# Sorted experts: the rows of a tile are fetched through an inverse table, where they were scattered to their slots

**Trace summary.** One profiled execution on the slowest core, in us unless ns is written; L12 is line 12 of the kernel. 1 busy time (PEld: TensorE's weight loads), 2 busy tenths in 40 slices (PEclk: granted clock), 3 DMA queues, 4 the chain that ended last, 5 costly groups with the idle time before them and its releaser, 6 DMA issues. The chain is left out here.

```text
span 2042.9 us, 30304 instructions
## 1 busy us (share of the span) xinstructions
PE 1702.0 (83%) x10409; PEld 798.9 (39%) x10409; DVE 1304.7 (64%) x3493; ACT 991.7 (49%) x1656; POOL 129.1 (6%) x236
## 2 busy tenths in 40 slices
PE   4489999999787497899999978847999999971897
PEld 3222322223323333677777432322222322240565
DVE  2589989894592367556665663346898989732233
ACT  4357766676434433343334122333676767731342
POOL 0200000001000000000000000020000000005232
PEclk8689999999798589999999977976899999975898
DMA  3311111002000304000000000022111110124202
GB/s 113 84 53 35 43 38 52 33 22 68 5 0 1 99 0 142 3 1 1 1 1 1 0 1 1 0 77 58 37 43 43 43 43 23 39 76 128 71 22 79
DMA packets 63724, 80.73 MB, mean 40 GB/s; under 512 B 13600, under 2 KB 44760, under 8 KB 63272
## 3 DMA queue, kind: packets, MB, share of 16 engines
q1 hardware_dynamic: 60440, 72.57, 11.5%
q0 software_dynamic: 2272, 4.69, 0.7%
q10 hardware_dynamic: 864, 1.57, 0.3%
HBM read 45.54 MB, written 35.59 MB: 40 GB/s over the span
## 5 line engine op out<-in xcount | busy, mean ns | idle before, releaser
L375 ACT ACTIVATE att_probs<-att_s 128x1024 f32<-128x1024 f32 (+3 forms) x640 | 538.8, 899 | 304.2 <-PE att_s L413 194.3
L335 DVE TENSOR_REDUCE att_pmax<-att_p 128x1 f32<-128x512 f32 x768 | 484.3, 683 | 61.0 <-PE att_p L400 56.4
L400 PE MATMUL att_p<-kb,qb 64*128 64x512 bf16 (+3 forms) x1280 | 358.4, 379 | 46.6 <-DVE att_pmax L335 25.5
L432 PE MATMUL att_acc<-att_probs,vb 128*9 128x512 f32 (+3 forms) x2560 | 322.5, 559 | 0.0
L413 PE MATMUL att_s<-qb,kb 64*128 64x512 bf16 (+3 forms) x1280 | 273.5, 372 | 34.1 <-DMA qb<-att_turned 29.3
L334 DVE CUSTOM_DVE_ANT_0 att_masked<-att_p,consts 128x128 bf16<-128x128 f32 (+3 forms) x512 | 232.2, 484 | 42.3 <-PE att_p L400 41.1
L400 PEld LDWEIGHTS att_p<-kb,qb 64*128 64x128 bf16 x1280 | 97.4, 95 | 412.6 <-DVE att_pmax L335 227.9
L1134 ACT ACTIVATE moa_probs<-moa_s_ps,moa_negmax 128x512 f32<-128x512 f32 x128 | 87.8, 696 | 201.2 <-DVE moa_negmax L1104 201.2
L1075 PE MATMUL moa_acc<-moa_turned,values 128*128 128x128 f32 x1024 | 142.2, 282 | 4.7 <-DVE moa_turned L1094 3.0
L1053 PE MATMUL moa_s_ps<-keys,queries 128*128 128x512 f32 (+3 forms) x352 | 126.0, 482 | 14.7 <-PEq L946 12.9
L1075 PEld LDWEIGHTS moa_acc<-moa_turned,values 128*128 128x128 f32 x1024 | 124.0, 191 | 31.1 <-DVE moa_turned L1094 25.3
(11 more groups left out here) (253 smaller groups left out, 2210.0 us busy)
## 6 DMA issues: line engine op xcount, KB each, us to landing
o_parts<-att_o_sb SPq DMA_DIRECT2D x62, 256.0 KB, 2.4
band<-near_band SPq DMA_DIRECT2D x8, 512.0 KB, 4.0
exp_w_sb<-in_L_ffn_w SPq DMA_DIRECT2D x4, 1024.0 KB, 8.3
att_strips<-o_parts SPq DMA_DIRECT2D x12, 256.0 KB, 3.6
near<-band SPq DMA_DIRECT2D x16, 192.0 KB, 3.7
kb<-k_rows SPq DMA_DIRECT2D x28, 96.0 KB
qb<-q_rows SPq DMA_DIRECT2D x28, 96.0 KB
slot_rows<-in_empty_rows SPq DMA_DIRECT2D x1, 2535.0 KB, 10.3
```

The costliest lines, as they stand in the source:

```text
L335: else: dve.tensor_reduce(place, p1[:, bank, 0:w], AX.X, ALU.max).then_inc(s_free, 1)
L375: act.activation(probs[:, x%N_PROBS, :, 0:w], s2[:, x%2, :, 0:w], ACT.Exp).then_inc(s_exp, 1)
L400: mm = pe.matmul(p1[:, bank, 0:w], qb[head(h), u, i*P:(i+1)*P], kb[head(h), u, k0:k0+w], start=True, stop=True)
L432: mm = pe.matmul(acc[strip:strip+HD+1, f:QB], vb[:, 2*n+h, t, :], probs[:, e%N_PROBS, h, 0:w], start=(t == 0 or (t == 1 and b > 0)), stop= ...
```

**Old kernel.**

| what | value |
|---|---|
| median of three runs | 2044.01 us |
| the profiled execution, its own time | 2044.72 us |
| its span in the profile | 2042.9 us |
| granted TensorE clock, mean over the span | 0.883 |
| busy: TensorE, VectorE, ScalarE, GpSimd | 1702.0, 1304.7, 991.7, 129.1 us |
| the experts' part in the span | 1832.7 to 2042.9 us |
| the 32 scatters of L1327, mean of one | 962 ns, 30.8 us busy |
| the 39 scatters of L1331, mean of one | 957 ns, 37.3 us busy |
| a bf16 product 64x128 by 128x128 elsewhere in the kernel (L417), mean of one; its weight load | 221 ns; 96 ns |

**Task.**

```python
# inputs: [2048, 128]; E = 8, TOPK = 2, D = 128, F = 512
gate_logits = inputs @ gate_kernel
weights, selected = jax.lax.top_k(gate_logits, TOPK)
weights = softmax(weights)
sort_idx = jnp.argsort(jnp.ravel(selected))
sorted_hidden = jnp.take(jnp.repeat(inputs, TOPK, axis=0), sort_idx, axis=0)
expert = jnp.repeat(jnp.arange(E), group_sizes)
layer_1 = sorted_hidden @ w0[expert]          # 128 -> 512
layer_2 = sorted_hidden @ w1[expert]          # 128 -> 512
layer_3 = (silu(layer_1) * layer_2) @ wo[expert]   # 512 -> 128
unsort = jnp.take(layer_3, jnp.argsort(sort_idx), axis=0)
out = jnp.sum((unsort * jnp.ravel(weights)[:, None]).reshape(-1, TOPK, D), axis=1)
```

**Change tried.** The token rows, each twice (once for each choice, with its gate weight), are stored by one DMA of SyncE in token order to `choice_rows`; it is issued between the two halves of the weight loads and waits for the rows. The row of choice i is row i, and behind the 4096 rows lie rows of zeros for the empty slots. VectorE works out from the slot numbers, with one-hot tiles in bf16, what TensorE sums with 32 products to an inverse table: for every slot the row that belongs in it (`sender`). GpSimd fetches the rows tile by tile with an indirect DMA through this table, five tiles ahead, and scatters the results through the same table. The comparison that gives each tile's expert moves behind the one-hot tiles.

```diff
 sync:
+                if half:
+                    sp.wait_ge(s_copy, 2 * NB + 1)
+                    sp.dma_start(choice_rows[0:2 * S, :].rearrange("(t p k) c -> p t (k c)", p=P, k=2),
+                                 token_rows[:, :, :, :].rearrange("p t k c -> p t (k c)")).then_inc(s_table, 16)
                 ...
-            sp.wait_ge(s_sent, 16 * COLS)
-            for g, (first, last) in enumerate(ROW_GROUPS):
-                sp.dma_start(rows[:, first:last, :], slot_rows[first * P:last * P, :].rearrange("(j p) c -> p j c", p=P)).then_inc(s_rows[g], 16)
 gpsimd:
+            def gather(j):
+                if j >= N_ROW_SIGNALS: pool.wait_ge(s_rows[j % N_ROW_SIGNALS], 16 * (j // N_ROW_SIGNALS))
+                pool.indirect_dma_start(rows[:, j, :], None, choice_rows, bass.IndirectOffsetOnAxis(sender[:, j:j + 1], 0)).then_inc(s_rows[j % N_ROW_SIGNALS], 16)
             pool.wait_ge(s_cleared, 16)
-            pool.wait_ge(s_copy, 2 * NB + 1)
-            pool.wait_ge(s_slot, 1)
-            for k in range(2):
-                for t in range(NT):
-                    pool.indirect_dma_start(slot_rows, bass.IndirectOffsetOnAxis(slot[:, k * NT + t:k * NT + t + 1], 0),
-                                            token_rows[:, k, t, :], None).then_inc(s_sent, 16)
+            pool.wait_ge(s_table, 16)
+            pool.wait_ge(s_sender, 1)
+            for j in range(GATHERS_AHEAD): gather(j)
             for j in range(SLOT_TILES):
+                if j + GATHERS_AHEAD < SLOT_TILES: gather(j + GATHERS_AHEAD)
                 pool.wait_ge(s_result, j + 1)
-                pool.indirect_dma_start(out_rows, bass.IndirectOffsetOnAxis(rows[:, j, D + 1:D + 2].bitcast(U32), 0),
+                pool.indirect_dma_start(out_rows, bass.IndirectOffsetOnAxis(sender[:, j:j + 1], 0),
                                         result[:, j % 4, :], None).then_inc(s_out[j % 4], 16)
 tensor:
+            for i in range(COLS):
+                if i % NT == 0: pe.wait_ge(s_at, i // NT + 1)
+                mm = pe.matmul(o_ps[:, 1, 0:80], at_place[:, i, :], sends[:, i, :, :].rearrange("p a j -> p (a j)"), start=(i == 0), stop=(i == COLS - 1))
+            mm.then_inc(s_map, 1)
             pe.wait_ge(s_expert, 1)
             ...
-                if j == ROW_GROUPS[group_of[j]][0]: pe.wait_ge(s_rows[group_of[j]], 16)
+                pe.wait_ge(s_rows[j % N_ROW_SIGNALS], 16 * (j // N_ROW_SIGNALS + 1))
             ...
-            pe.wait_ge(s_slot, 1)
             pe.wait_ge(s_w, 16 * 12)
+            pe.wait_ge(s_sender, 1)
 vector (the slots' numbers in slot_f as before):
-            dve.tensor_copy(slot[:, :], slot_f[:, :]).then_inc(s_slot, 1)
+            dve.tensor_tensor(value[:, :], c.choice_no[:, :], slot_f[:, :], ALU.subtract)
+            link(dve.tensor_copy(slot[:, :], slot_f[:, :]))
+            dve.tensor_scalar(within[:, :], slot[:, :], P - 1, None, ALU.bitwise_and)
+            link(dve.tensor_scalar(tile_of[:, :], slot[:, :], 7, None, ALU.logical_shift_right))
+            dve.tensor_copy(place[:, 0, :], within[:, :])
+            dve.tensor_copy(place[:, 1, :], tile_of[:, :])
+            link(dve.tensor_copy(value_parts[:, 0, :], value[:, :]))
+            link(dve.tensor_tensor(value_parts[:, 1, :], value[:, :], value_parts[:, 0, :], ALU.subtract))
+            for k in range(2):
+                cols, many = slice(k * NT, (k + 1) * NT), NT
+                link(dve.tensor_tensor(at_tile[:, cols, :], c.counting_bf[:, 0:40].unsqueeze(1).to_broadcast([P, many, 40]),
+                                       place[:, 1, cols].unsqueeze(2).to_broadcast([P, many, 40]), ALU.is_equal))
+                for part in range(2):
+                    ins = dve.tensor_tensor(sends[:, cols, part, :], at_tile[:, cols, :],
+                                            value_parts[:, part, cols].unsqueeze(2).to_broadcast([P, many, 40]), ALU.mult)
+                link(ins)
+                dve.tensor_tensor(at_place[:, cols, :], c.counting_bf[:, :].unsqueeze(1).to_broadcast([P, many, P]),
+                                  place[:, 0, cols].unsqueeze(2).to_broadcast([P, many, P]), ALU.is_equal).then_inc(s_at, 1)
+            (tile_reached, tile_f and tile_expert: moved here, from before the offsets)
+            dve.wait_ge(s_map, 1)
+            link(dve.tensor_tensor(sent_f[:, :], c.own_no[:, :], o_ps[:, 1, 0:40], ALU.add))
+            link(dve.tensor_tensor(sent_f[:, :], sent_f[:, :], o_ps[:, 1, 40:80], ALU.add))
+            dve.tensor_copy(sender[:, :], sent_f[:, :]).then_inc(s_sender, 1)
```

More of the change, by code:

```diff
@@ L1255, with swiglu_experts @@
 SLOT_TILES = 2 * S // P + 7
-ROW = D + 2
-ROW_GROUPS = [(0, 1), (1, 3), (3, 7), (7, 15), (15, 23), (23, 31), (31, 39)]
-def swiglu_experts(nc, tag, c, src, gate_w, token_ids, slot_rows, s_cleared, out_rows, w0, w1, wo, gain, x, out, s_store):
+ROW = D + 1
+GATHERS_AHEAD = 5
+N_ROW_SIGNALS = 8
+def swiglu_experts(nc, tag, c, src, gate_w, choice_rows, s_cleared, out_rows, w0, w1, wo, gain, x, out, s_store):
     E = 8
@@ L1279, in swiglu_experts @@
         tile_f = sb("tile_f", [P, 40]); tile_expert = sb("tile_expert", [P, 40], mybir.dt.int32)
-        offset = sb("offset", [P, COLS, E]); slot_f = sb("slot_f", [P, COLS]); slot = sb("slot", [P, COLS], U32)
-        token_rows = sb("token_rows", [P, 2, NT, ROW])
+        offset = sb("offset", [P, COLS, E]); slot_f = sb("slot_f", [P, COLS]); slot = sb("slot", [P, COLS], mybir.dt.int32); within = sb("within", [P, COLS], mybir.dt.int32); tile_of = sb("tile_of", [P, COLS], mybir.dt.int32)
+        place = sb("place", [P, 2, COLS], BF16); value = sb("value", [P, COLS]); value_parts = sb("value_parts", [P, 2, COLS], BF16)
+        at_place = sb("at_place", [P, COLS, P], BF16); at_tile = sb("at_tile", [P, COLS, 40], BF16); sends = sb("sends", [P, COLS, 2, 40], BF16)
+        sent_f = sb("sent_f", [P, 40]); sender = sb("sender", [P, 40], U32)
+        token_rows = sb("token_rows", [P, NT, 2, ROW])
         rows = sb("rows", [P, SLOT_TILES, ROW])
@@ L1288, in swiglu_experts @@
         s_turn = sem("tokens_turned"); s_copy = sem("token_rows_copied"); s_hot = sem("choices_ready"); s_rank = sem("ranks_ready"); s_sum = sem("sums_ready")
-        s_slot = sem("slots_ready"); s_expert = sem("tile_experts_ready"); s_sent = sem("rows_sent")
-        s_rows = [sem(f"rows_loaded{g}") for g in range(len(ROW_GROUPS))]
+        s_at = sem("choices_placed"); s_map = sem("map_summed"); s_sender = sem("senders_ready"); s_expert = sem("tile_experts_ready"); s_table = sem("choice_rows_stored")
+        s_rows = [sem(f"rows_gathered{i}") for i in range(N_ROW_SIGNALS)]
         s_xt_ps = sem("tile_turned"); s_xt = sem("tile_copied"); s_ht_ps = sem("hidden_turned"); s_ht = sem("hidden_copied"); s_a = sem("a_ready"); s_b = sem("b_ready")
@@ L1295, in swiglu_experts @@
         s_both = sem("results_added"); s_last = sem("results_turned"); s_x = sem("x_ready")
-        group_of = {j: g for g, (first, last) in enumerate(ROW_GROUPS) for j in range(first, last)}
         sent = lambda i, j: 16 * len(range(i, j, 4))
@@ L1403, in copy @@
                 for k in range(2):
-                    act.activation(token_rows[:, k, 4 * b:4 * b + 4, 0:D], turn_ps[:, b % 2, :].rearrange("p (t d) -> p t d", d=D), ACT.Copy).then_inc(s_copy, 1)
+                    act.activation(token_rows[:, 4 * b:4 * b + 4, k, 0:D], turn_ps[:, b % 2, :].rearrange("p (t d) -> p t d", d=D), ACT.Copy).then_inc(s_copy, 1)
             copy(0)
@@ L1440, in _ @@
             link(dve.memset(tiles_of[:, :, 0:4], 0.0))
-            dve.tensor_copy(token_rows[:, :, :, D + 1].bitcast(U32), token_ids)
             dve.wait_ge(s_logit, 1)
@@ L1459, in _ @@
             link(dve.tensor_tensor(gate[:, 1, :], ratio[:, :], gate[:, 0, :], ALU.mult))
-            dve.tensor_copy(token_rows[:, :, :, D], gate[:, :, :]).then_inc(s_copy, 1)
+            dve.tensor_copy(token_rows[:, :, :, D].rearrange("p t k -> p k t"), gate[:, :, :]).then_inc(s_copy, 1)
             dve.wait_ge(s_hot, 1)
@@ L1481, in _ @@
             ends = tiles_of[:, at, 4:4 + E]
-            dve.tensor_tensor(tile_reached[:, :, :], c.tile_no[:, :].unsqueeze(2).to_broadcast([P, 40, E - 1]),
-                              ends[:, 0:E - 1].unsqueeze(1).to_broadcast([P, 40, E - 1]), ALU.is_ge)
             link(dve.tensor_tensor(counted[:, :], ends, counted[:, :], ALU.subtract))
-            dve.tensor_reduce(tile_f[:, :], tile_reached[:, :, :], AX.X, ALU.add)
             link(dve.tensor_scalar(counted[:, :], counted[:, :], float(P), None, ALU.mult))
-            dve.tensor_copy(tile_expert[:, :], tile_f[:, :]).then_inc(s_expert, 1)
             link(dve.tensor_tensor(offset[:, :, :], prefix[:, now, PAD:PAD + COLS, :], count, ALU.subtract))
@@ L1493, in _ @@
             link(dve.tensor_reduce(slot_f[:, :], offset[:, :, :], AX.X, ALU.add))
-            dve.tensor_copy(slot[:, :], slot_f[:, :]).then_inc(s_slot, 1)
```

(38 more changed lines are left out.)

**Outcome.** New time over old: 0.9866, so faster.

| | before | after |
|---|---|---|
| first set of runs, median of five each | 2047.32 us | 2024.61 us |
| ratio, 95% interval | | 0.9866 (0.984 to 0.9893) |
| second set, the changed kernel once more, ratio | | 0.9833 (0.9792 to 0.9873) |
| profiled execution, its own span | 2042.9 us | 2013.7 us |
| start of the experts' part | 1832.7 us | 1832.8 us |

The change is faster, by 1.3% in the first set and 1.7% in the second. One of the five runs of the first set was slow, the profiled one: a stage far ahead of the change (1100 to 1300 us) had a granted clock of 0.64 where it was 0.89 before, so the ratio leaves it out and the profile shown here is that of the second set. The first profile gives nearly the same durations inside the experts' part: the first turn 36.6 us after the part's start, where the table has 36.1, and 145.0 us from there to the end.

What follows compares the result with a forecast made beforehand. GpSimd's serial scatters were taken to bound the stretch before the first tile. From slot_f at 1852.8, 1.6 + 9.6 + 2.5 + 0.7 + 0.9 + 2.4 + 0.3 gave a first turn near 1870.8 us; forecast 2016.5 us, range 2008 to 2026.

Steps and rivals of the forecast that it cites:

- one-hot tiles: VectorE, before the first turn: per half three of 640 columns (2.5 us) and one of 2048 (2.3 us), 9.6 us.
- GpSimd's issue bounds the stretch before the first tile: Between slots and first turn, TensorE idle 44.6 us behind 32 scatters, one each 1.27 us; the change removes them.
- slot_f ready: Slot numbers on VectorE, start of the new chain: 0.8 us earlier, at 1852.8 us, as the experts' comparison moved.
- small operations: VectorE operations behind slot_f: about 0.2 us each, like the cast of 32 columns, 1.6 us in all.
- last 16 products: TensorE products that end the inverse table, before the first turn: an estimated 2.5 us.
- sums: Sums with PSUM after the last products, before GpSimd starts the first gather: 0.7 us.
- GpSimd's start: GpSimd starts 0.9 us after its number is ready, as before the change.
- the first gather and the turn: End of the chain: the first gather lands 2.4 us after GpSimd starts, then 0.3 us to the first turn.
- the f32 comparison of 280 columns: Price basis for VectorE's one-hot tiles: 0.45 us for 280 columns, giving about 0.16 us plus 1 ns a column.
- the weights, delayed by the store of the rows: Weight loads before the first turn: second half starts near 1847, 5.2 MB at 270 GB/s, done about 1866 us, barely hidden.
- The strongest way to the other side: In the loop, gather plus scatter overrun the tile: 4.0 us each, 31 us lost, 2048 us; chance of slower 0.04.

**Why the prediction was right.**

The main cause: 32 indirect DMAs, issued by GpSimd one behind the other at 1.26 us each with TensorE idle, and the load back behind them, stood before the first tile. The change puts a chain of 12.7 us on VectorE and TensorE, which works out the inverse table, and one gather in their place, and lets the other 38 gathers go out beside the tiles. The first tile's turn comes 36.1 us after the start of the experts' part where it came after 65.7, 29.6 us earlier, and from there to the end nothing is faster. With half of the scatters taken out of the kernel before, the first tile came 20.2 us earlier, 16 times 1.26 us. With all 39 gathers of the changed kernel put ahead of its first tile, it came 48.1 us later, of which 47.6 are the issue of 38 gathers at 1.25 us, and the kernel was slower than before the change (2065.6 us against 2052.9 in the same set of runs, ratio 1.0085 with 1.0054 to 1.0115). Scattering and fetching cost nearly the same to issue; what gains is where they stand.

Point by point:

- That GpSimd's issue bounds the stretch before the first tile, with a scatter each 1.27 us: right. The new order moves the first turn by 29.6 us and leaves the rest in place, the loop with the tail within 0.4 us and, in the two executions compared, the stages ahead within 0.1.
- The sum, term by term in us, forecast against measured: slot_f ready at 1852.8 against 1852.4; small operations 1.6 against 1.3; one-hot tiles 9.6 against 9.4; last 16 products 2.5 against 1.3; sums 0.7 against 0.6; GpSimd's start 0.9 against 0.9; the first gather and the turn 2.7 against 2.8. The first turn was forecast at 1870.8 us and came at 1868.8. The one term that was clearly mis-sized is the products: the last 16 products of 80 columns were put at 2.5 us, 0.16 each, an estimate for which the prediction names no row, and they take 1.25 us together, 0.08 each. The small operations, eight at 0.2 us, partly overlap. The one-hot tiles' 9.6 us is a little more than the prediction's own price of 0.16 us plus 1 ns a column makes of them, 9.2 us.
- That a one-hot tile in bf16 costs as much a column as the f32 comparison of 280 columns: right. 2048 columns took 2.29 us and 640 took 0.82, where the 280 in f32 had taken 0.45. By the Trainium skill, page "VectorE: DVE Perf Modes", section "The perf-mode tier table (the rule you actually need)", a `tensor_tensor` of 2048 elements takes 2293 ns in the plain mode and 1224 ns in the doubled mode of 16-bit data; section "What auto-detection actually checks" asks step ±1 of every tensor for that mode. The 2.29 us agree with the plain mode, and here one operand of each comparison is a number repeated along the last dimension; no run tried a dense form.
- That the weights, delayed by the store of the rows, would be there at 1866 us, hidden but only just: right. In the changed kernel the last of them landed at 1864.7 us, 4.2 us ahead of the first turn. With the inverse table left out the first turn waited for the last weight load, 32.2 us into the part, and came 3.9 us earlier than in the changed kernel.
- The strongest way to the other side, that a gather and a scatter don't fit beside a tile and each tile takes 0.8 us longer: it did not come. 32 indirect DMAs in 56 us are 31.3 us of work, and with 0.3 us of issue after each some 41 of the 56. TensorE was busy in all of them.
- The first gather landed 2.7 us after its issue, where 2.4 us were forecast. The Trainium skill, page "DMA: Bandwidth & Descriptors", section "Anatomy of one DMA — SWDGE (gpsimd) path", gives about 2.0 us fixed and the bytes at 436 GB/s, which for 66 KB is an estimate of 2.15 us; the trace's 2.4 to 2.7 us for the 39 gathers are a little above it. With the inverse table left out, the first gather ran beside the weight loads and took 6.4 us.

The size: 27.5 us were forecast, and the two sets of runs give ratios of 0.9866 (0.984 to 0.9893) and 0.9833 (0.9792 to 0.9873). From 2044 us these are 27 and 34 us, with the trace's 29.6 between them. The time forecast was 2016.5 us, within 2008 to 2026. The median was 2024.6 us in the first set, 8 us above it, and 2016.3 in the second. That the second agrees to 0.2 us is luck: its runs spread over 10 us, and the kernel before had medians of 2044.0 us in the three runs that the forecast started from, 2047.3 in the first set and 2052.9 in the second. How the time of the stages ahead spreads from run to run (1831.2 to 1837.9 us in the four profiles of the second set) is larger than the error of the sum, and what sets it was not looked into.

**What to carry to other kernels.**

Where a list of indirect DMAs stands before a loop, price the issue of each on its queue (here 1.26 us for 128 rows) and ask which of them the first pass of the loop needs: turning a scatter of everything into a gather of each tile, through an inverse list, leaves one on the path, even though the total rises from 71 to 78. The price of the inverse list is a chain of its own (12.7 us here), and it is only worth shortening down to the next thing that ends: here 3.9 us, then the weights set the first tile, with the rows close behind. A change of some 4 us in 2000 is read from the stretch in the trace, not from the times.

**What the runs showed that was not expected.**

The store of the rows opens a gap in the weight loads. SyncE issues it between the two halves and waits there for the last row. The DMA view of the changed kernel, 1832 to 1852 us in 40 equal slices (busy tenths of the DMA engines, then GB/s):

```profile
DMA  0009559999999999999999930000004999999999
GB/s 0 0 0 86 49 160 369 389 406 356 373 406 406 401 401 372 342 307 294 292 292 289 243 79 19 11 0 0 0 0 163 345 359 351 345 324 351 330 332 363
```

From about 1843.5 to 1847 us hardly anything moves, though 3 MB of weights are still to come: SyncE waits 6.8 us for ScalarE's copies of the rows. Before, the same stretch ran full:

```profile
DMA  0003699998999999999999999999999999999999
```

The prediction had the second half of the weights start near 1847 us, but not that the DMA engines would stand idle until then. At present it is hidden by the 4.2 us that the weights have to spare; whether it could be filled without delaying the store was not tried.

A small one: the result scatters take 985 ns each in the first profile of the changed kernel, where they took 957 before, 1.1 us more over the 39. With all gathers put ahead of the loop they took 969 ns and the gathers 948 where they take 970 beside the tiles. So some 16 ns of a scatter and 22 ns of a gather go with the two kinds side by side, under 2 us in all, and where the other 12 ns of the scatter come from was not looked into.

```profile
L1336 POOL DMA_INDIRECT out_rows<-exp_result,exp_sender x39 | 38.4, 985 | 43.7 <-DVE exp_result L1534 43.4 <-issue 0.3
...
L1328 POOL DMA_INDIRECT exp_rows<-choice_rows,exp_sender x39 | 37.8, 970 | 68.5 <-DVE exp_sender L1523 56.9 <-issue 11.6
```
